# A three-layer decoder block on one core: x in 16-bit halves, an unnormalised pooled row, six shared pairs ahead of the tiles

**Trace summary.** The page is one execution under the profiler, slowest core; times in us unless marked ns, Lnnn a source line. Parts: engine busy times, 40 slices in busy tenths (PEclk is TensorE's granted clock), DMA queues, the critical chain, the costliest instruction groups (busy, mean ns, idle before and its releaser), DMA issues.

```text
span 1387.3 us, 32777 instructions
## 1 busy us (share of the span) xinstructions
PE 1320.8 (95%) x10495; PEld 1119.8 (81%) x10496; DVE 883.0 (64%) x2232; ACT 616.8 (44%) x1108; POOL 562.9 (41%) x826
## 2 busy tenths in 40 slices
PE   4999999999999999699999999999999999999996
PEld 2788888878888878588888888888888888888874
DVE  3678888888886766345545545545545546877776
ACT  2566666666665553233333333333333334444433
POOL 1235566666566655032222222222222234444442
PEclk8899999999999999899999999999999999999998
DMA  6345566555554333333322222222222226665652
GB/s 195 107 143 169 184 200 195 177 183 180 164 172 134 100 107 108 87 68 78 70 65 69 64 65 69 63 65 70 63 65 69 64 78 201 183 183 187 175 157 69
DMA packets 201025, 167.99 MB, mean 121 GB/s; under 512 B 113954, under 2 KB 160804, under 8 KB 200932
## 3 DMA queue, kind: packets, MB, share of 16 engines
q1 hardware_dynamic: 178036, 122.80, 32.2%
q0 software_dynamic: 12960, 35.54, 7.4%
q10 hardware_dynamic: 9936, 8.46, 1.8%
HBM read 83.18 MB, written 64.91 MB: 107 GB/s over the span
## 4 chain that ended last, share of the span: by engine, by line
PE 52%; POOL 21%; issue 17%; DVE 5%; ACT 2%; DMA 1%; SPq 1%; ACTq 0%; POOLq 0%; DVEq 0%
PE ps L1068 31%; PE ps L1272 14%; POOL expert_rows L511 8%; POOL nrm L489 3%; POOL area L525 3%; PE ps L1092 2%; POOL area L533 2%; POOL nrm L491 1%; POOL nrm L493 1%; DVE area L800 1%; POOL nrm L486 1%; PE ps L1130 1%; POOL area L555 1%; DVE area L1007 1%; PE ps L1142 1%
## 5 line engine op out<-in xcount | busy, mean ns | idle before, releaser
L1068 PE MATMUL ps<-area,wall 128*128 128x256 f16 x4944 | 561.7, 273 | 19.1 <-DMA area<-expert_rows 10.1
L1068 PEld LDWEIGHTS ps<-area,wall 128*128 (+1 forms) x4944 | 481.2, 98 | 84.2 <-issue 26.5
L998 DVE SCALAR_TENSOR_TENSOR area<-area,ps 128x1024 f32<-128x1024 f32 x71 | 86.7, 1222 | 197.2 <-ACT area L705 190.1
L1272 PE MATMUL ps<-wall,area 128*128 x1704 | 197.8, 273 | 3.4 <-issue 3.4
L1272 PEld LDWEIGHTS ps<-wall,area 128*128 128x128 f16 x1704 | 165.4, 98 | 26.8 <-issue 7.8
L548 POOL DMA_INDIRECT expert_out<-area,dest x142 | 138.8, 977 | 81.7 <-POOL dest L543 50.0
L697 ACT CAST area<-area 128x1024 f16<-128x1024 f32 x71 | 74.2, 1045 | 209.4 <-DVE area L992 209.4
L543 POOL TENSOR_TENSOR dest<-second,area 128x2 uint32<-128x2 uint32 x71 | 14.8, 209 | 361.6 <-ACT area L701 332.6
L511 POOL DMA_INDIRECT expert_rows<-area,posr x128 | 128.3, 1002 | 32.5 <-issue 32.5
L705 ACT ACTIVATE area<-ps 128x1024 f32<-128x1024 f32 x71 | 72.7, 1023 | 150.3 <-PE ps L1068 150.3
L995 DVE TENSOR_TENSOR area<-area 128x1024 f16<-128x1024 f32 x71 | 87.0, 1226 | 80.1 <-ACT area L697 80.1
(11 more groups left out here) (154 smaller groups left out, 2016.9 us busy)
## 6 DMA issues: line engine op xcount, KB each, us to landing
area<-expert_out SPq DMA_DIRECT2D x64, 256.0 KB, 3.9
area<-in_wunits SPq DMA_DIRECT2D x54, 256.0 KB, 3.5
area<-in_xT SPq DMA_DIRECT2D x32, 256.0 KB
area<-in_x SPq DMA_DIRECT2D x32, 256.0 KB, 2.9
area<-in_cT SPq DMA_DIRECT2D x32, 256.0 KB, 3.4
area<-in_ctxt SPq DMA_DIRECT2D x32, 256.0 KB, 3.0
x_rows<-area SPq DMA_DIRECT2D x32, 256.0 KB
x_cols<-area SPq DMA_DIRECT2D x32, 256.0 KB, 3.9
```

The costliest lines, as they stand in the source:

```text
L998: v.scalar_tensor_tensor(out=tthg, in0=tthg, scalar=1.0, in1=g_ps, op0=ALU.add, op1=ALU.mult).then_inc(thg_s, 1)
L1068: last = mm(acc_ps[:, hch * TR:(hch + 1) * TR], wunit(e, w * DC + ch, pw, hch * P, (hch + 1) * P), xT[:, at:at + TR], start=ch == 0 and k ...
L1272: last = mm(ty_ps[:, h, :], thT[c.slot(2)][:, pa, at:at + P], wdown(ec, hch, pw), start=hch == 0 and k == 0, stop=hch == HC - 1 and k == 2)
```

**Starting point.**

| | before |
|---|---|
| median of the timed runs | 1391.76 us |
| profiled execution, its own time | 1389.58 us |
| span of its profile | 1387.3 us |
| TensorE matmul busy | 1320.8 us, 95% |
| VectorE busy | 883.0 us, 64% |
| ScalarE busy | 616.8 us, 44% |
| GpSimd busy | 562.9 us, 41% |
| matmuls of the tiles' and shared pairs' upward products (L1068), idle before them | 19.1 us, of which 10.1 us for a DMA of expert_rows |
| a shared pair in the last stage | 72 matmuls of 128x256 fp16 |

**Task.**

```python
# x, ctx: (64, 128, 256) fp32
# layer A: gated linear recurrence, then layer norm
Bu_proj = (x @ B_w.T) @ C_w.T
h = exclusive_scan(sigmoid(log_decay), Bu_proj)      # along the 128 positions
x = layernorm(x + sigmoid(x @ gate_w.T + gate_b) * h)
# layer B: attention in both directions against ctx
Sim = (x @ w1)[:, :, None] + (ctx @ w2)[:, None, :] + einsum('bid,bjd->bij', x * w3, ctx) + b_sim
hq_hat = softmax(Sim, 2) @ ctx
Batt = softmax(max(Sim, 2), 1)                       # one weight for each position
hc_bar = einsum('bi,bid->bd', Batt, x)               # the pooled context, one row a sequence
x = layernorm(x + concat([x, hq_hat, x * hq_hat, x * hc_bar]) @ W_qv + b_qv)
# layer C: top 2 of 8 experts (256 -> 512 -> 256, silu gate) and one shared expert for all rows
moe = sum over the 2 chosen e of softmax_weight_e * ((silu(x @ w1[e]) * (x @ w3[e])) @ w2[e])
shared = (silu(x @ sw1) * (x @ sw3)) @ sw2
out = layernorm(x + moe + shared)
```

**Modification.**

- `xT` and `gm` are kept as high and low fp16 halves, and each fp32 product with them becomes three 16-bit products. The high half of the next pair's xT is cast on ScalarE and its low half made on GpSimd during the step before; the halves of `gm` are made once, at the start. The weights in `gm` are scaled by 256, and the scale is taken out in the tanh and in `apow`.
- The row of attention weights is spread over the partitions without being divided by its sum; the sum travels as a 129th column, and VectorE divides the four columns `hc` afterwards. The two matmuls that spread it are issued later in the step, behind the transposes of x2.
- FILL is 6. The final sums have five steps with two pairs (4, 8, 12, 16, 20) where they had four.
- The pads are stored before the wait for the scattered rows, which now stands before the first tile load.
- In the last stage the low half of the hidden columns is made in two parts, half on VectorE and half on GpSimd.
- x has two buffers where it had three, and `normed` uses the storage of the tiles' `txT`.

```diff
-FILL = 5
+FILL = 6
-        p_ps = bank(5)[:, 0:2 * P].rearrange("p (s n) -> p s n", s=2)
+        p_ps = bank(5)[:, 0:2 * P + 2].rearrange("p (s n) -> p s n", s=2)
-        x_sb = a.ring(3, W2)
+        x_sb = a.ring(2, W2)
+        xT16 = a.take(W2).bitcast(F16).rearrange("p (a n) -> p a n", a=2)
-        gm = a.take(DC * 512).rearrange("p (c n) -> p c n", c=DC)
+        gm = a.take(DC * 512).bitcast(F16).rearrange("p (a c n) -> p a c n", a=2, c=DC)
-        EXTRA = (5, 10, 15, 20)
+        EXTRA = (4, 8, 12, 16, 20)
...
 # sync: the load of xT waits for its low half, the pads go ahead of the wait for the rows
-                    sp.wait_ge(gate_mm, i + 1)
+                    sp.wait_ge(xTlo_s, i + 1)
                     load_xT(i + 2)
...
             sp.wait_ge(cnti_s, 1)
-            for i in range(4):
-                sp.wait_ge(row_out[i], 64 * (NP // 4))
             for e in range(E):
                 at = sp.value_load(cnt_i[0:1, e:e + 1], min_val=0, max_val=ROWS - TR)
                 sp.dma_start(xs[bass.ds(at, TR), :].rearrange("(h p) d -> p h d", h=2), padrow[:, :, :]).then_inc(pad_out, 16)
             sp.wait_ge(table_s, 1)
+            for i in range(4):
+                sp.wait_ge(row_out[i], 64 * (NP // 4))
...
 # gpsimd
+                if real(i + 1):
+                    pool.wait_ge(xThi_s, i + 2)
+                    g.tensor_tensor(xT16[:, 1, :], xT_sb[(i + 1) % 2], xT16[:, 0, :], ALU.subtract).then_inc(xTlo_s, 1)
                 if real(e):
                     scatter(e, 1)
...
-                g.tensor_tensor(chT[f % 2][:, 1, :], ch32, chT[f % 2][:, 0, :], ALU.subtract).then_inc(clo_s, 1)
+                g.tensor_tensor(chT[f % 2][:, 1, H:2 * H], ch32[:, H:2 * H], chT[f % 2][:, 0, H:2 * H], ALU.subtract).then_inc(clo_s, 1)
...
 # scalar
+            s_.activation(gm[:, 0, :, 0:D], gw_raw, ACT.Copy, scale=WSCALE).then_inc(gm_s, 1)
-                    s_.copy(gm[:, k, D:2 * D], gm_ps[k]).then_inc(gm_s, 1)
+                    s_.activation(gm[:, 0, k, D:2 * D], gm_ps[k], ACT.Copy, scale=WSCALE).then_inc(gm_s, 1)
...
-                    s_.activation(two(th), gate_ps, ACT.Tanh, scale=0.5).then_inc(th_s, 1)
+                    s_.activation(two(th), gate_ps, ACT.Tanh, scale=0.5 / WSCALE).then_inc(th_s, 1)
+                if real(i + 1):
+                    act.wait_ge(xT_in[(i + 1) % 2], 16 * turn(i + 1, 2) + 16)
+                    wait(act, gate_mm, i + 1)
+                    s_.copy(xT16[:, 0, :], xT_sb[(i + 1) % 2]).then_inc(xThi_s, 1)
...
-                    s_.activation(erow[:, :], vrow_ps, ACT.Exp, bias=nvmax[:, 0:1], scale=1.0,
-                                  accum_out=vsum[:, 0:1]).then_inc(verow_s, 1)
-                    act.wait_ge(vinv_s, b + 1)
-                    s_.activation(vsel, ident[0:2, 0:2].unsqueeze(2).to_broadcast([2, 2, P]), ACT.Copy, scale=vinv[:, 0:1]).then_inc(vsel_s, 1)
+                    s_.activation(erow[:, 0:P], vrow_ps, ACT.Exp, bias=nvmax[:, 0:1], scale=1.0,
+                                  accum_out=erow[:, P:P + 1]).then_inc(verow_s, 1)
...
 # vector: the low halves of gm at the start
+            dve.wait_ge(gm_s, 1)
+            v.scalar_tensor_tensor(out=gm[:, 1, :, 0:D], in0=gw_raw, scalar=WSCALE, in1=gm[:, 0, :, 0:D],
+                                   op0=ALU.mult, op1=ALU.subtract).then_inc(gmlo_s, 1)
+            for k in range(DC):
+                dve.wait_ge(gm_s, k + 2)
+                v.scalar_tensor_tensor(out=gm[:, 1, k, D:2 * D], in0=gm_ps[k], scalar=WSCALE, in1=gm[:, 0, k, D:2 * D],
+                                       op0=ALU.mult, op1=ALU.subtract).then_inc(gmlo_s, 1)
...
-                    dve.wait_ge(verow_s, b + 1)
-                    v.reciprocal(vinv[:, :], vsum[:, :]).then_inc(vinv_s, 1)
...
                     dve.wait_ge(pc_mm, b + 1)
+                    v.reciprocal(vinv[:, :], p_ps[:, :, P]).then_inc(vinv_s, 1)
...
                     dve.wait_ge(hc_s, b + 1)
+                    dve.wait_ge(vinv_s, b + 1)
+                    v.tensor_tensor(hcn[:, :].rearrange("p (c s) -> p c s", s=2), hc[:, :].rearrange("p (c s) -> p c s", s=2),
+                                    vinv[:, :].unsqueeze(1).to_broadcast([P, DC, 2]), ALU.mult).then_inc(hcn_s, 1)
+                    dve.wait_ge(hcn_s, b + 1)
...
-                                                          scalar=hc[:, ch * 2 + s:ch * 2 + s + 1], in1=Wqv_sb[:, ch, :],
+                                                          scalar=hcn[:, ch * 2 + s:ch * 2 + s + 1], in1=Wqv_sb[:, ch, :],
...
 # vector, last stage: between the sums of a pair and the gate of the next
+                if t:
+                    c_lo(f - 1, 1)
                 c_stt1(f)
...
 # tensor
-                            last = mm(bp_ps[:, s, :], part(xT_sb[a % 2], ch, s), gm[:, ch, D:2 * D], start=ch == 0, stop=ch == DC - 1)
+                            for k, (pa, pw) in enumerate(PARTS):
+                                last = mm(bp_ps[:, s, :], part(xT16[:, pa, :], ch, s), gm[:, pw, ch, D:2 * D],
+                                          start=ch == 0 and k == 0, stop=ch == DC - 1 and k == 2)
...
-                            last = mm(gate_ps[:, s, :], part(xT_sb[a % 2], ch, s), gm[:, ch, 0:D],
-                                      start=a == 0 and ch == 0, stop=a > 0 and s == 1 and ch == DC - 1)
+                            for k, (pa, pw) in enumerate(PARTS):
+                                last = mm(gate_ps[:, s, :], part(xT16[:, pa, :], ch, s), gm[:, pw, ch, 0:D],
+                                          start=a == 0 and ch == 0 and k == 0, stop=a > 0 and s == 1 and ch == DC - 1 and k == 2)
...
-                    pe.wait_ge(vsel_s, b + 1)
-                    for s in range(2):
-                        last = mm(p_ps[:, s, :], vsel[:, s, :], erow[:, :], start=True, stop=True)
-                    last.then_inc(pc_mm, 1)
 # and behind the transposes of x2
+                if real(b):
+                    pe.wait_ge(verow_s, b + 1)
+                    for s in range(2):
+                        last = mm(p_ps[:, s, :], ident[0:2, s:s + 1].to_broadcast([2, P]), erow[:, :], start=True, stop=True)
+                    last.then_inc(pc_mm, 1)
```

More of the change, by code:

```diff
@@ L125, in build @@
         ones_b = sb("ones_b", [P, P], BF16)
+        scales_b = sb("scales_b", [3, P], BF16)
         iota8 = sb("iota8", [P, E])
@@ L152, in build @@
         scol = sb("scol", [P, 2])
-        vsum = sb("vsum", [2, 1])
-        vinv = sb("vinv", [2, 1])
-        erow = sb("erow", [2, P])
+        erow = sb("erow", [2, P + 1])
+        vinv = sb("vinv", [P, 2])
         hc = sb("hc", [P, 4])
+        hcn = sb("hcn", [P, 4])
         lg = sb("lg", [P, 2, E])
@@ L179, in build @@
         dest = sb("dest", [P, TU, 2], U32)
-        AREA = 22750
+        AREA = 22686
         area = sb("area", [P, AREA])
         a = Arena(area, 0, AREA)
-        x_sb = a.ring(3, W2)
+        x_sb = a.ring(2, W2)
+        xT16 = a.take(W2).bitcast(F16).rearrange("p (a n) -> p a n", a=2)
         xT_sb = a.ring(2, W2)
@@ L199, in build @@
         w1row = a.take(D)
-        vsel = qT[0:2, 0:2 * P].rearrange("p (s n) -> p s n", s=2)
         x1 = a.ring(2, W2)
@@ L215, in build @@
         bias_part = [wx[0:1, 0, k, :].bitcast(BF16) for k in range(2)] + [wx[0:1, 1, 0, :].bitcast(BF16)]
+        gw_raw = x2T[0].bitcast(F32).rearrange("p (c n) -> p c n", c=DC)
         Bw_sb = x1[0][0:S, 0:D]
@@ L237, in build @@
         acc = r.ring(2, W2)
-        normed = r.ring(2, W2)
+        normed = [t.bitcast(F32) for t in txT[0:2]]
         ysh = ysh + r.ring(2, W2)
         k1_in, k2_in = sems("k1_in k2_in")
-        x_in = [sem(f"x_in{i}") for i in range(3)]
+        x_in = [sem(f"x_in{i}") for i in range(2)]
         c_in = [sem(f"c_in{i}") for i in range(4)]
@@ L257, in build @@
         out_done = [sem(f"out_done{i}") for i in range(2)]
-        pool_k, exp_s, rw_s, bias_in_s, part_s, rest_s, dk_s, set_mm, apow_s, gm_s, wplus_s, pad_s = sems(
-            "pool_k exp_s rw_s bias_in_s part_s rest_s dk_s set_mm apow_s gm_s wplus_s pad_s")
+        pool_k, exp_s, gmlo_s, xThi_s, xTlo_s, rw_s, bias_in_s, part_s, rest_s, dk_s, set_mm, apow_s, gm_s, wplus_s, pad_s = sems(
+            "pool_k exp_s gmlo_s xThi_s xTlo_s rw_s bias_in_s part_s rest_s dk_s set_mm apow_s gm_s wplus_s pad_s")
         whi_s, wlo_s = sems("whi_s wlo_s")
@@ L270, in build @@
             "bpw_s nsmax_s vcol_s gated_s rinv_s anorm_s bn1_s mv1_s lg_s m8_s i8_s idx_s oh_s ohb_s xmeta_s")
-        nvmax_s, vinv_s, vsel_s, place_s, count_s, pm_s, posf_s, posr_s, bn2_s, mv2_s, x1hq_s, hc_s, wx_s = sems(
-            "nvmax_s vinv_s vsel_s place_s count_s pm_s posf_s posr_s bn2_s mv2_s x1hq_s hc_s wx_s")
+        nvmax_s, vinv_s, hcn_s, place_s, count_s, pm_s, posf_s, posr_s, bn2_s, mv2_s, x1hq_s, hc_s, wx_s = sems(
+            "nvmax_s vinv_s hcn_s place_s count_s pm_s posf_s posr_s bn2_s mv2_s x1hq_s hc_s wx_s")
```

(51 more changed lines are left out.)

**Forecast.** TensorE was taken to bound the pair steps, as far as VectorE lets it. From 1391.8 us, minus 20 (pair steps), minus 11 (seam), plus 3 (start) gave 1364 us, 8 times in 10 between 1352 and 1378.

**After the run.** The edit hardly moved the run time (-0.47%).

| | before | changed |
|---|---|---|
| median of the timed runs beside each other | 1389.99 us | 1383.62 us |
| ratio to before, 95% interval | 1 | 0.9953 [0.9941, 0.9964] |
| span of the profile | 1387.3 us | 1379.9 us |
| TensorE busy | 1320.8 us, 95% | 1302.6 us, 94% |
| VectorE busy | 883.0 us | 895.7 us |

The account below looks back on a forecast made before the run.

Parts of the forecast that it names:

- TensorE alone sets the pace in the pair steps: Pair steps, 200 to 300 us: TensorE busy 100.00 of 100 us, so shortening its work shortens the step, as far as VectorE lets it.
- 24 half-precision matmuls at 2.62 us against 3.45: Pair steps, products with xT: 16 fp32 records become 24 matmuls of 256 columns, saving 0.83 us a step, 26.6 over 32.
- the cast and the subtraction have a step of slack: Pair steps: ScalarE's cast and GpSimd's subtraction of about 1.2 us are made a step ahead, so have a step of slack.
- a quarter of the gain, 6.6 us: Pair steps: given back for VectorE's reciprocal and multiplication, about 0.2 us, without a gap around the step's start; 20 us left.
- 11 us for the seam: Before the tiles: sixth pair and earlier pads fill TensorE's 10.1 us wait; 96 matmuls take 10.5 instead of 12.91 us.
- its 565.6 us: Seam: the time given for the last scatter's landing, before which no pads go out.
- nothing for the last stage: Last stage: loses a pair, gets extra sums more densely, VectorE takes half of GpSimd's subtraction; nothing net.
- 3 us for the start: Start: weight splits and the cast and subtraction ahead of the first product cost 3 us more.
- Its sentence for the other side: Pair steps: 1.2 us on GpSimd lands whole in the fixed order, step grows 0.4 us; with VectorE late last, about 1396 us.
- A slower kernel: Whole kernel: the outcome slower than before, chance 0.03, against faster 0.94 and within 0.3% 0.03.

**Why the forecast of 1364 us was wrong.**

The main cause, stated outright: the products with xT became 0.83 us a step shorter, as forecast, but the two small operations that feed them, a 1.16 us subtraction on GpSimd and a 0.62 us cast on ScalarE, delay what TensorE waits for in the step, and took back 1.0 us a step. With the subtraction cut to two of 512 columns the kernel took 1362.5 us instead of 1383.6 and a step 0.63 us less, and with the cast cut as well 1351.8 us and another 0.39 us a step less.

- The forecast said that TensorE alone sets the pace in the pair steps, because it was busy 100 of 100 us at full clock there. This held for the kernel before and not for the changed one, where TensorE waits 5.9 us in 100. ScalarE's copy for the router product ended only 1.0 us before TensorE needed it, and a full TensorE hides how close the next chain runs.
- It priced 24 half-precision matmuls at 2.62 us against 3.45. Right: they run 2.62 us from first start to the next product.
- It said that the cast and the subtraction have a step of slack because they are made a step ahead. This is the step that failed. Their own results have that slack. But engines serve in a fixed order, and what stands behind them has not: the second norm behind the subtraction, the softmax's exponentials behind the cast. Putting the subtraction ahead of the first norm, where GpSimd idled, changed nothing (1383.1 us), as it then lengthened VectorE's work beside it from 2.38 to 3.60 us a step. The 31 steps took 476.7 us, where 468.1 less 25.7 would be 442.4. Of these 34.3 us, 21 are waits of TensorE for ScalarE and VectorE in the trace, and about 10, an estimate from the mean clock of 0.97 to 0.98 over 400 us, are the clock.
- It gave back a quarter of the gain, 6.6 us, for VectorE's added reciprocal and multiplication. With subtraction and cast cut, the 31 steps took 445.1 us where 442.4 were to be reached, so all the other changes inside the pair steps together hold back 2.7 us. The row of attention weights that is spread without being divided was not tried by itself, and what it gives or takes stays open.
- It counted 11 us for the seam, the stretch from the last pair step to the first tile: 11.7 us came, counted for like work. The two parts were named rightly, a wait of 10.1 us filled and 96 matmuls from 12.91 to 10.75 us. With the pads stored late again the kernel took 0.5% longer, and with five shared pairs, and the sums spaced for them, 0.4%. If its 565.6 us was meant as the landing of the last scatter, that is the landing of a pad; the last scatter of the kernel before landed at 554.0 us:

```profile
551.38 2.63 DMA expert_rows<-area,posr
```

- It counted nothing for the last stage, which gave 4.3 us beyond the pair that left it; TensorE's waits there fell from 17.6 to 14.1 us. With five shared pairs and the sums as before, but the low half split between VectorE and GpSimd, the last stage took 237.6 us instead of 241.5, so the split gave 3.9 us of it.
- It counted 3 us for the start: 0.8 us came by the first gate product. The kernel before had idled 3.0 us right ahead of that product, and the changed one does not.
- Its sentence for the other side said that 1.2 us on GpSimd would land whole in the fixed order and grow the step by 0.4 us. The step grew by 0.28 us (8.6 over 31), but not in that way: of GpSimd's operation 0.63 us landed and not 1.2, and ScalarE's cast, which the sentence left out, added 0.39. A slower kernel was given 3 in 100, although nothing in the rows spoke against such a delay; that the kernel is not slower is owed to the seam and the last stage.

The kernel is faster at all because of the seam and the last stage: with only the changes behind the pair steps it took 1373.5 us, ratio 0.9889, so that the rest of the change took back 0.6%.

**What to carry to other kernels.**

Before the bottleneck engine's work is shortened, measure on the timeline how long before it each of its inputs is ready: that margin (1.0 us here, for 0.83 us saved and 1.8 us of new work on two engines), and not the busy share of the others, bounds the gain. An operation added to an engine with a third of its time free is not free; ask what stands behind it in that engine's order, and whether its memory reads collide with a neighbour's. If a gain can be had by filling a wait and by shortening it, compute both, and add the clock that the wait would cost.

**What the runs showed of the hardware.**

Behind some of TensorE's waits of 1.2 us, five of nine between 100 and 400 us, the granted clock fell to half: it was 0.50 from 282.1 to 284.0 us, a group of four fp32 records took 1.91 us instead of 1.03, and the mean clock over 100 us was 0.97. What sets the five apart from the other four is not shown. With the subtraction cut to two columns the waits between 100 and 400 us were 0.7 us and less, and the clock stayed at 1.00 there. The Trainium skill tells of two levels, 1.2 and 2.4 GHz, in "TensorE: Matmul & The Clock Gate", Part 1; the granted 0.50 and 1.00 agree with them.

Moving a 1.16 us GpSimd subtraction with SBUF inputs beside VectorE's two-input operations made those longer by about its own length, from 1258 to 1864 ns each in the mean, two a step.
